# A two-stage window-attention layer on one core: order of the setup loads and folds, a restack on two queues, and two VectorE turns moved

**Trace summary.** The page is one execution under the profiler, slowest core; times in us unless marked ns, Lnnn a source line. Parts: engine busy times, 40 slices in busy tenths (PEclk is TensorE's granted clock), DMA queues, the critical chain, the costliest instruction groups (busy, mean ns, idle before and its releaser), DMA issues. The chain is left out here.

```text
span 4652.3 us, 120951 instructions
## 1 busy us (share of the span) xinstructions
PE 4461.5 (96%) x46988; PEld 3121.1 (67%) x46988; DVE 4041.0 (87%) x6707; ACT 3686.7 (79%) x6671; POOL 1390.4 (30%) x1008
## 2 busy tenths in 40 slices
PE   3999999997999999999999999999999999999994
PEld 2677777774666666666666666666666666666663
DVE  6888888885989989989989889989989989989885
ACT  1677777774888888888888888888888888888883
POOL 2455555553121222321222222212221222212210
PEclk7999999998999999999999999999999999999997
DMA  7666666663222235522553255424642355235525
GB/s 276 154 160 155 160 161 167 163 156 79 63 63 58 65 73 100 105 63 63 104 98 75 62 94 97 87 61 82 108 87 62 78 100 103 63 66 105 98 61 111
DMA packets 1094688, 475.03 MB, mean 102 GB/s; under 512 B 847243, under 2 KB 1023083, under 8 KB 1093995
## 3 DMA queue, kind: packets, MB, share of 16 engines
q1 hardware_dynamic: 1062024, 455.56, 43.8%
q10 hardware_dynamic: 31779, 11.74, 1.2%
q0 software_dynamic: 320, 0.01, 0.0%
HBM read 183.45 MB, written 78.07 MB: 56 GB/s over the span
## 5 line engine op out<-in xcount | busy, mean ns | idle before, releaser
L1305 DVE CUSTOM_DVE_ANT_0 g_probs<-g_s_ps,gbias 128x1024 f32<-128x1024 f32 x1568 | 1903.8, 1214 | 22.0 <-PE g_s_ps L1140 18.3
L1223 ACT ACTIVATE g_probs<-g_probs,row_min 128x1024 f32<-128x1024 f32 x1568 | 1796.4, 1146 | 7.1 <-DVE row_min L1305 6.3
L1120 PE MATMUL g_t_ps<-ident,g_probs 128*128 128x128 f32 x12544 | 1672.6, 276 | 0.6 <-DVE g_probs_t L1294 0.3
L1120 PEld LDWEIGHTS g_t_ps<-ident,g_probs 128*128 128x128 f32 x12544 | 1396.4, 141 | 400.4 <-issue 288.9
L1294 DVE COPY g_probs_t<-g_t_ps 128x512 f32<-128x512 f32 x1568 | 1075.2, 686 | 335.5 <-PE g_t_ps L1120 333.4
L1214 ACT ACTIVATE g_probs_t<-g_t_ps 128x512 f32<-128x512 f32 x1568 | 933.2, 595 | 478.7 <-PE g_t_ps L1120 470.1
L1140 PE MATMUL g_s_ps<-g_kstack,g_qstack 128*128 128x512 f16 x3136 | 934.3, 380 | 7.9 <-DMA g_qstack<-g_ql 7.3
L1163 PE MATMUL g_o_ps<-g_probs_t,g_vals 128*32 128x256 f32 x12544 | 838.8, 385 | 0.4 <-DVE g_probs_t L1294 0.4
L1163 PEld LDWEIGHTS g_o_ps<-g_probs_t,g_vals 128*32 128x32 f32 x12544 | 327.9, 109 | 465.7 <-issue 268.0
L1355 POOL TENSOR_TENSOR fin<-fin,out_row 128x512 f32<-128x512 f32 x98 | 125.6, 1282 | 754.9 <-DVE fin L1273 754.9
L1140 PEld LDWEIGHTS g_s_ps<-g_kstack,g_qstack 128*128 128x128 f16 x3136 | 307.0, 98 | 27.4 <-DMA g_qstack<-g_ql 7.6
(11 more groups left out here) (157 smaller groups left out, 5449.8 us busy)
## 6 DMA issues: line engine op xcount, KB each, us to landing
stack<-parts SPq DMA_DIRECT2D x1024, 98.0 KB
chunk<-in_x SPq DMA_DIRECT2D x49, 512.0 KB, 8.1
strip<-in_x SPq DMA_DIRECT2D x32, 784.0 KB, 7.3
net<-done_strip SPq DMA_DIRECT2D x32, 784.0 KB, 4.4
tokens<-net SPq DMA_DIRECT2D x196, 128.0 KB, 2.8
g_kstack<-g_kh SPq DMA_DIRECT2D x392, 64.0 KB, 2.0
g_kstack<-g_kl SPq DMA_DIRECT2D x392, 64.0 KB, 2.0
g_res<-token_rows SPq DMA_DIRECT2D x49, 512.0 KB, 3.6
```

What stands on the lines that cost most here:

```text
L1120: mm = t.transpose(t_ps[:, k, m * P:(m + 1) * P], probs[:, u % BUFS, at:at + P], c["ident"][:, :])
L1223: a.activation(of, of, ACT.Exp, bias=row_min[:, u % BUFS:u % BUFS + 1], scale=-1.0, accum_out=row_sum[:, v % 2, u:u + 1]).then_inc(exp_don ...
L1305: v_.tensor_tensor_reduce(probs[:, s % BUFS, :], s_ps[:, b, :], c["gbias"][:, h, at:at + GW, :].rearrange("p r c -> p (r c)"), 1.0, 3.0e38 ...
```

**Old kernel.**

- median of 3 runs (lowest, highest): 4656.99 us (4654.17, 4657.58)
- profiled execution's own time, and its span: 4654.38 us, 4652.3 us
- TensorE (PE) busy: 4461.5 us (96%)
- VectorE (DVE) busy: 4041.0 us (87%)
- ScalarE (ACT) busy: 3686.7 us (79%)
- first stage: TensorE's wait for the large table ended at: 17.8 us
- first stage: VectorE's statistics, 98 operations: 61.8 us busy, 22.9 us of waiting for chunks
- DMA engines' busy share, 66 to 82 us and 82 to 92 us: 0.96 and 0.38
- statistics complete (start of the aggregation): 91.34 us
- first normalized strip starts: 97.98 us

**Reference program.**

```python
def mha(x, qkv_w, proj_w, proj_b, rel_table, rel_idx):
    q, k, v = split((x @ qkv_w.T))                       # 4 heads of 32
    attn = einsum('bhnd,bhmd->bhnm', q, k) * hd ** 0.5
    bias = rel_table[rel_idx]                            # N x N x 4
    attn = softmax(attn + bias)
    return (attn @ v) @ proj_w.T + proj_b

def tblock(x, ...):
    net = layernorm(mha(x) + x) * ln_g + ln_b
    return (net @ fc1_w.T + fc1_b) @ fc2_w.T + fc2_b + net

net = window_partition(_gn(x), 7, 7);   net = tblock(net, b_...)   # 1024 windows of 49
net = window_partition(net, 32, 32);    net = tblock(net, g_...)   # 49 windows of 1024
return x + net
```

**Change tried.** Three parts. In the setup stage ScalarE issues the weights first, then the small bias table, then the large one (g_table); TensorE folds the weights and reorders the small table first and the large one last, and VectorE stops for the parts of the fold after 5, 7 and 14 chunks and not after 34, 37 and 41. In the block stage the first half of the first strip is restacked by SyncE's queue (heads 0 and 1) and ScalarE's (heads 2 and 3). In the grid stage VectorE's turn of the first half's rstd moves from step 2 to step 1, and the second half's inversion and its turn from step 2 to step 3.

```diff
--- before.py
+++ after.py
@@ -275,14 +275,6 @@
         def _(eng):
             nc.scalar.preload_act_table_set("natural_log_exp_and_others")
 
-            table = w["g_table"]
-            for h in range(NH):
-                src = bass.AP(table.tensor, h * GREL * GREL, [[1, GW], [1, GRUN]])
-                eng.dma_start(gbias_in[GW * h:GW * (h + 1), :], src).then_inc(gbias_loaded, 16)
-
-            src = bass.AP(w["b_table"].tensor, 0, [[1, BW], [BREL * BREL, NH], [1, BRUN]])
-            eng.dma_start(bbias_in[:, :, :], src).then_inc(bbias_loaded, 16)
-
             n = 0
             for p in "bg":
                 for dst, src in (
@@ -294,16 +286,21 @@
                     eng.dma_start(dst, src).then_inc(loaded, 16)
                     n += 1
             assert n == N_LOADS
-
+            src = bass.AP(w["b_table"].tensor, 0, [[1, BW], [BREL * BREL, NH], [1, BRUN]])
+            eng.dma_start(bbias_in[:, :, :], src).then_inc(bbias_loaded, 16)
+            table = w["g_table"]
+            for h in range(NH):
+                src = bass.AP(table.tensor, h * GREL * GREL, [[1, GW], [1, GRUN]])
+                eng.dma_start(gbias_in[GW * h:GW * (h + 1), :], src).then_inc(gbias_loaded, 16)
+
+            eng.wait_ge(reordered, 1)
+            eng.activation(bbias[:, :, :].rearrange("p h m -> p (h m)"), ps[:, BBIAS_BANK, BBIAS_AT:BBIAS_AT + NH * BT],
+                           ACT.Copy).then_inc(bias_kept, 1)
             for n in range(BIAS_PIECES):
                 h, e = n % NH, n // NH * PIECE_ROWS
-                eng.wait_ge(reordered, n + 1)
+                eng.wait_ge(reordered, n + 2)
                 eng.activation(gbias[:, h, e:e + PIECE_ROWS, :], ps[:, BIAS_BANKS[h], 0:PIECE_ROWS * GW],
                                ACT.Copy, scale=-1.0).then_inc(bias_kept, 1)
-            eng.wait_ge(reordered, BIAS_PIECES + 1)
-            eng.activation(bbias[:, :, :].rearrange("p h m -> p (h m)"), ps[:, BIAS_BANKS[0], 0:NH * BT],
-                           ACT.Copy).then_inc(bias_kept, 1)
-
             eng.wait_ge(dve, D_GROUPVAR)
             eng.activation(small[:, 4:5], small[:, 3:4], ACT.Ln, bias=eps[:, 0:1]).then_inc(act, 1)
             eng.wait_ge(act, 1)
@@ -359,20 +356,6 @@
         @block.tensor
         def _(t):
             t.wait_ge(made, 9 + NH + 1)
-            t.wait_ge(gbias_loaded, 16 * NH)
-            for n in range(BIAS_PIECES):
-                h, e = n % NH, n // NH * PIECE_ROWS
-                if n >= NH:
-                    t.wait_ge(bias_kept, n - NH + 1)
-                rows = gbias_in[GW * h:GW * (h + 1), :]
-                for a in range(RPT):
-
-                    at = e + RPT - 1 - a
-                    piece = bass.AP(rows.tensor, rows.offset + at * GREL, [list(rows.ap[0]), [GREL, PIECE_ROWS], [1, GW]])
-                    mm = t.matmul(ps[GW * a:GW * (a + 1), BIAS_BANKS[h], 0:PIECE_ROWS * GW],
-                                  flip_g[GW * h:GW * (h + 1), :], piece, start=True, stop=True)
-                mm.then_inc(reordered, 1)
-            t.wait_ge(bias_kept, BIAS_PIECES)
             t.wait_ge(loaded, 16 * N_LOADS)
             t.wait_ge(vecs_loaded, 16 * N_VECS)
             for n, p in enumerate("bg"):
@@ -398,9 +381,25 @@
 
                 rows = bass.AP(band.tensor, band.offset + (BW - 1 - i) * BREL,
                                [list(band.ap[0]), list(band.ap[1]), [BREL, BW], [1, BW]])
-                mm = t.matmul(ps[:, BIAS_BANKS[0], 0:NH * BT], flip_b[:, i, :, :].rearrange("p a c -> p (a c)"), rows,
+                mm = t.matmul(ps[:, BBIAS_BANK, BBIAS_AT:BBIAS_AT + NH * BT], flip_b[:, i, :, :].rearrange("p a c -> p (a c)"), rows,
                               start=(i == 0), stop=(i == BW - 1))
             mm.then_inc(reordered, 1)
+            t.wait_ge(gbias_loaded, 16 * NH)
+            for n in range(BIAS_PIECES):
+                h, e = n % NH, n // NH * PIECE_ROWS
+                if n == BIAS_BANKS.index(BBIAS_BANK):
+                    t.wait_ge(bias_kept, 1)
+                if n >= NH:
+                    t.wait_ge(bias_kept, n - NH + 2)
+                rows = gbias_in[GW * h:GW * (h + 1), :]
+                for a in range(RPT):
+
+                    at = e + RPT - 1 - a
+                    piece = bass.AP(rows.tensor, rows.offset + at * GREL, [list(rows.ap[0]), [GREL, PIECE_ROWS], [1, GW]])
+                    mm = t.matmul(ps[GW * a:GW * (a + 1), BIAS_BANKS[h], 0:PIECE_ROWS * GW],
+                                  flip_g[GW * h:GW * (h + 1), :], piece, start=True, stop=True)
+                mm.then_inc(reordered, 1)
+            t.wait_ge(bias_kept, BIAS_PIECES + 1)
             t.wait_ge(dve, D_STATS)
             t.matmul(ps[:, 6, 0:1], group_avg[:, :], mean_var[:, 0:1], start=True, stop=True).then_inc(pe, 1)
             t.wait_ge(dve, D_STATS + 3)
@@ -470,10 +469,11 @@
 
 N_LOADS = 8
 N_VECS = 10
-FOLD_AT = (34, 37, 41)
+FOLD_AT = (5, 7, 14)
 PIECE_ROWS = 15
 BIAS_PIECES = NH * GSPAN // PIECE_ROWS
 BIAS_BANKS = (0, 1, 6, 7)
+BBIAS_BANK, BBIAS_AT = BIAS_BANKS[3], 0
 D_DIAG = 1 + 2 * 3 + 2 * 6 + 1
 D_STATS = D_DIAG + 2
 D_GROUPVAR = D_STATS + 4
@@ -492,6 +492,7 @@
 K_COPIES = (False, False, True, True)
 RESTACK = 16 * NH * 4
 FILL_HEADS = 1
+FIRST_HEADS = 2
 
 
 def load_tokens(sp, net1, tokens, w, tokens_in):
@@ -562,6 +563,16 @@
         for s in range(-1, NSTRIP + 1):
             body(s, s // 2, s % 2)
 
+    def restack_half(dma, half, heads):
+
+        cols = slice(half * HS, (half + 1) * HS)
+        for h in heads:
+            for n in range(4):
+
+                at, step = Q_COPIES[n], 2 + K_COPIES[n] - Q_COPIES[n]
+                dma.dma_start(stack[half][HD * n:HD * (n + 1), :, h, 0:HS],
+                              parts[HD * h:HD * (h + 1), at:at + step + 1:step, cols]).then_inc(stacked[half], 16)
+
     with nc.Block() as block:
         @block.sync
         def _(sp):
@@ -579,17 +590,10 @@
                     if there(s + 1, NSTRIP) and i % 2:
 
 
-                        cols = slice(half * HS, (half + 1) * HS)
                         u = (s + 1) * UPS + i
                         sp.wait_ge(taken["q"], u + 1)
                         sp.wait_ge(taken["k"], u + 1)
-                        for h in range(NH):
-                            for n in range(4):
-
-                                first, step = Q_COPIES[n], 2 + K_COPIES[n] - Q_COPIES[n]
-                                sp.dma_start(stack[half][HD * n:HD * (n + 1), :, h, 0:HS],
-                                             parts[HD * h:HD * (h + 1), first:first + step + 1:step, cols]
-                                             ).then_inc(stacked[half], 16)
+                        restack_half(sp, half, range(FIRST_HEADS) if s < 0 and half == 0 else range(NH))
                 if there(s - 1, NSTRIP):
 
                     sp.wait_ge(unit_done, s * UPS)
@@ -711,6 +715,11 @@
                 for i in range(UPS):
                     u = s * UPS + i
                     b = i % 2
+                    if s < 0 and i == 2:
+
+                        a.wait_ge(taken["q"], 2)
+                        a.wait_ge(taken["k"], 2)
+                        restack_half(a, 0, range(FIRST_HEADS, NH))
                     if there(s + 1, NSTRIP):
                         a.wait_ge(made["v"], u + UPS + 1)
                         v5 = vals[:, 1 - p, i, :].rearrange("p (n o d) -> p n o d", o=2, d=HD)
@@ -960,9 +969,9 @@
         return (v, n // GROUP, n % GROUP) if there(v, NWIN) else None
 
     O_DONE = [LAG + UNITS // 2 - 2, LAG - 2]
-    INV_STEP = [UNITS // 2 + 2, 2]
+    INV_STEP = [UNITS // 2 + 2, 3]
     INV_BLOCKS = P // SQUARE
-    RSTD_STEP = [2, 20]
+    RSTD_STEP = [1, 20]
     LAST_X_STEP = 8
 
     def split_count(kind, half, v):
```

**Effect.** Change in run time: -0.56%.

| | before | after |
|---|---|---|
| median of 6 runs each (lowest, highest) | 4655.85 us (4654.02, 4657.58) | 4630.27 us (4622.96, 4632.4) |
| ratio, 95% interval | | 0.9944 (0.9934 to 0.9955) |
| span of the profiled execution | 4652.3 us | 4623.9 us |
| weights landed, first stage | 48.6 us | 28.4 us |
| statistics complete | 91.34 us | 89.46 us |

What follows compares the result with a forecast made beforehand. The prediction took TensorE to set the pace in the 1024-token stage and VectorE to limit the first stage's statistics once the weights land. It summed 4657 - 10 - 4 = 4643 us, predicted 4643.5 us, range 4638 to 4652.

Steps and rivals of the forecast that it cites:

- The 10 us: Grid stage: TensorE's whole wait for VectorE's fin read, 0.21 us in each of 48 windows, is taken away: -10 us.
- The forecast shift of about 0.6 us in fin's start: Grid stage: moving rstd and inversion brings VectorE's fin read about 0.6 us forward, more than the 0.21 us waited.
- The feared new wait: Grid stage, slow case: TensorE's wait in the windows merely moves instead of going away.
- 4 us forecast: First stage: weights start at once, so the statistics end at 87 us instead of 91.3 us: -4 us.
- The 62 us: First stage: VectorE's work after the weights land, 44 chunks at 1.25 us and 6.7 us of fold.
- the claim that full buffers cover the large table's transfer: First stage: the large table's transfer falls where seven full chunk buffers cover it.
- The landing: First stage: weights issued first land at 25 us, where they landed at 48.6 us before.
- 0 forecast: Split restack: the second half still ends about where it did and TensorE waits for it at 131.74 us: 0.
- some 4 us forward: Split restack: the first half comes some 4 us earlier, but ScalarE spends 5 us issuing and delays the last quarter's parts.
- the range: Whole kernel: predicted time between 4638 and 4652 us, around 4643.5 us.
- the failed term: Grid stage: the -10 us for TensorE's wait for fin in the sum 4657 - 10 - 4.
- The forecast's slow case: Whole kernel: weights need 31 us or more, VectorE's 62 us start at 35 us, restack 3 us late, wait moves: 4667 us.

Runs made afterwards that it cites:

- second kernel: Changed kernel with the grid stage's two turns put back, new setup order and split restack kept: 4650.44 us, ratio 0.9992.
- the four kernels with the old first stages: Kernel before, 4653.24 us; against it, both grid turns moved, 4629.57 us; only the rstd turn, 4643.22 us; only the inversion, 4640.32 us.

**Why the prediction was wrong: the right wait, at less than half of its size.**

- **The mechanism of the grid stage was right.** TensorE's product that makes k goes into a PSUM bank that VectorE must first have read, the read called fin. The prediction said that TensorE waits for this read once per window, that VectorE's turn of the reciprocal deviations (rstd) and its inversion of the row sums stand ahead of it, and that moving them away takes the wait out. With these two moves alone the kernel took 4629.57 us beside 4653.24 us, 23.7 us less; the whole change gave 25.6 us. This is the main cause of the measured gain: the time from the start of the scores to the start of the next transposes fell from 1.34 to 0.86 us in each window, and 48 x 0.48 = 23.0 us. That TensorE was held by this read, and not by SyncE's transfers, is in its waits: between 1000 and 4500 us it waited for restacked q or k once in the kernel before, 7.3 us at the stage's start, and once after, 7.1 us.
- **The step that failed is its size: 10 us was put down for it, 23.7 us came.** The 10 us were the total of the trace's row of matmul waits, 0.21 us per window. That row counts from the modelled end of the matmuls ahead (scores that start at 2058.24 and are given 0.59 us), while an unhindered next product starts 0.43 us after their start; the time in between, and the longer row of the delayed product, 0.70 us instead of 0.59, are lost too. Another reading of the same trace had the size: two steps later the same three operations take 0.86 us from start to start (2062.91 to 2063.77), where nothing holds them. The row of the weight loads' waits for fin, 49.0 us, hinted that more was at stake than 10.2 us, but is not the size either: it fell by 33.3 us, to 15.7 us. The Trainium skill says in Perfetto Trace Analysis, section Tensor Engine Instruction (MATMUL, LD_WEIGHTS), that the end of a matmul in the profile is estimated from its size and not observed. The trace agrees: the unhindered k product starts 0.43 us after scores whose row lasts 0.59 us. With the rstd turn alone moved, the row of matmul waits for fin fell to 0.5 us in all, the kernel gained 10.0 us, and 0.28 us per window was still there to be had (1.14 us from scores to transposes, and not 0.86).
- **That nothing would replace the wait held.** The forecast shift of about 0.6 us in fin's start came as 0.58 us, VectorE had idle time at the end of step 1, and the later inversion cost nothing in the kernel with these two moves alone. The feared new wait did not come.
- **The first stage: 4 us forecast, 1.9 us in the profile.** The prediction had the weights land at 25 us and 62 us of VectorE's work behind them, so the end of the statistics at 87 us. The 62 us were right (61.0 us, and 61.4 us in a second kernel with the same order); so was the claim that full buffers cover the large table's transfer, since VectorE waited for a chunk only once in that time, 0.52 us. The landing was mis-sized: 28.4 and 29.4 us. VectorE ends at 89.46 us (90.71 us in the second kernel) instead of 91.34 us. Of how the queues share the engines while the weights load, no run isolates a cause.
- **The split restack: 0 forecast, and 0 at the third unit.** Part of the first strip's restack was given from SyncE's queue to ScalarE's. The forecast that it would bring the first half some 4 us forward did not hold: the first scores came 2.3 us earlier than before, and the strip had been normalized 1.8 us earlier. ScalarE's eight issues took 5.56 us, and it returned to its copies after 6.32 us; so the parts of the second half came later, SyncE began its issues for them at 118.76 us where it had begun at 118.21 us, and the third of the strip's four units had its scores at 131.93 us instead of 131.74 us. So what the first stage won was given back here. The Trainium skill says in DMA: Bandwidth & Descriptors, section Issuing engines are not separate DMA queues, that transfers started from several engines share the same DMA engines and only the time to issue is saved. The trace agrees as to the issues: SyncE's queue is relieved of 8 of them, 0.70 us each, and ScalarE pays the same for them out of its own work.
- **A difference at the very end that was not forecast.** With the order of the first stages and the split kept and the grid's turns put back the kernel took 4650.44 us beside 4653.24 us, and the interval of that ratio, 0.9982 to 1.0001, does not tell it from no change. What its profile shows is at the other end of the kernel: VectorE's wait for the last rows is 11.6 us there and 11.8 us in the whole change, and 14.7 to 15.1 us in the four kernels with the old first stages. It goes with SyncE's queue issuing its loads no later than ScalarE's, where it was some 0.3 us behind; no run shows what turned the order around.
- The measured time left the range by the failed term: with 23 us in place of 10 us the sum is 4657 - 23 - 4 = 4630 us. That this meets the measured 4630.27 us so closely is luck, since the 4 us of the first stage did not come where they were forecast. The forecast's slow case is added up 1 us too high: 35 + 62 us is 5.7 us behind 91.3, and with 3 us for the restack that makes 4666 us and not 4667; nothing hangs on it.

**What to carry to other kernels.**

Size a wait of the busiest engine by the distance between starts, at the place with the wait and at a like place without it, times how often it occurs; a row of matmul waits that starts from modelled ends showed 0.21 us here where 0.48 us was lost, and with one of the two moves nothing where 0.28 us was. When an engine that others share a PSUM bank with is about to read it, put its small operations behind that read or into a step in which it idles: here an operation of 0.31 us on VectorE ahead of one read cost TensorE 0.20 us in each of 48 windows. Giving some of a queue's issues to a computing engine only moved the wait here, since the transfers behind depend on that engine's next results.

**What was not expected of the hardware.**

- TensorE's busy time depends on its waits: the same 46988 matmuls are 4461.5 us before, 4447.7 us with the two moves of the grid stage alone and 4444.1 us after the whole change, and the k product's pair is 0.70 us where it is held back and 0.59 us where it is not. Of the 0.48 us lost per window 0.27 us stood in rows that count as busy, and 48 x 0.27 = 13.0 us, near the 13.8 us that the two moves took off. A busy share of 96% in both profiles hid a gain of 0.5%.
- Moving the rstd turn alone, 0.31 us of VectorE in its own row, gave 0.20 us per window. The operation behind it starts 0.23 us after it (2055.99 to 2056.22), which is nearer to what the move gave than the length of its row.
- The same 1.5 MB of weights, issued first instead of behind the 2 MB of the large table, landed 20.2 us earlier (48.6 to 28.4 us), and the stage ended only 1.9 us earlier: VectorE stood idle for 15.08 us of that time in one piece, and its waits for transfers add up to 22.5 us, where before they were 22.9 us in many pieces.
- Two queues issue two loads of 896 KB each at the very end, within 0.33 us of each other: before the change ScalarE's issued first, and its loads landed 10.6 us after their issue (median of two), SyncE's 12.5 us; after it, with SyncE's first, SyncE's took 10.6 us and ScalarE's 12.4 us. VectorE starts with a load of SyncE's, and its wait went from 15.02 to 11.83 us.
